# A cross-attention kernel: two copies between partition halves, issued per head pair by ScalarE right behind its casts instead of by SyncE

## The chip, the cores and the metric

The kernel runs on one core of one Trainium2 chip. The metric is device time in microseconds (us); lower is better.

## What is computed

Two layers of cross attention, one after the other, in float32: 2 batches of 2048 rows of 512 features, 128 context tokens of 1024 features, 16 heads of 64. Each layer is this, cut to what matters:

```python
q = hidden_states @ Wq ; k = encoder_hidden_states @ Wk ; v = encoder_hidden_states @ Wv
logits = jnp.einsum('bhqd,bhkd->bhqk', q, k) * scale      # per head, 64 deep
logits = logits + col_bias[None, None, :, :]              # masks at four token columns
probs = jax.nn.softmax(logits, axis=-1)
out = jnp.einsum('bhqk,bhkd->bhqd', probs, v)
out = out.transpose(0, 2, 1, 3).reshape(B, HW, HEADS * HEAD_DIM)
return out @ Wo + bo + residual
```

## The kernel before

Every float32 matrix is split into a high part and a low part of type fp32r, and a product is made of three matmuls: high by high, low by high, high by low. Everything lies transposed, features on the 128 partitions and 512 rows of x along the free axis.

The work is cut into 16 chunks of 512 rows (8 for each layer), and each chunk into 8 head pairs, so 128 pairs k = 0 to 127. After a start-up, in which the first layer's keys and values are made, a loop over steps k (the list STEPS, 138 of them) works on several pairs at once. In step k TensorE does, in this order: logits_a(k+1) (2 matmuls, L578), logits_b(k) (2, L591), probs_v(k-1) (4, L604), the output projection of an earlier pair in two parts (12, L620), and project_q(k+3) (12, L555); every fourth step has the row sums too (denominators, L612). In the first 8 steps the second layer's keys and values take the place of the output projection (L658, L661).

ScalarE in step k does q_hi(k+2) (two casts of the projected q from PSUM to the tile qa, L737, 64 partitions each), exps(k) (L821), side_maxima(k+1) (four small copies to ident, L744), probs_high(k) (p_hi, L828), copy_o(k-1) (L835), o_high(k-6) (L846), and in some steps a cast of a weight slice (L856) or of an x tile (L749). GpSimd makes p_lo from probs and p_hi (probs_low, L1141), and VectorE makes qb, the low part of q (q_lo, L946), block and full maxima, and sums.

The logits of a head are 64 deep in the high part. Partitions 64 to 95 of qa and of qb carry copies of q's high part: dup_q(k) issues them as two DMAs, qa's lower 32 rows to qa[64:96] (L448) and qa's rows 32 to 63 to qb[64:96] (L450). logits_a(k) waits for the first (dupa_in), logits_b(k) for the second (dupb_in). qa, qb and the logits' PSUM tiles have two buffers each, so that the copies of pair k may not be written before the matmuls of pair k-2 have read the tiles (lga_done for qa, lg_done for qb). q's PSUM tile has one buffer: project_q(k+3) waits until q_hi(k+2) and q_lo(k+2) have read it.

All DMAs of the loop are issued by SyncE (SP), in one program order: a transfer stands behind the waits of those ahead of it. In a step that order is dup_q(k+2), max_row(k+1) (the row of maxima to qb, L457), spread (L475), loads and stores of x, weight slices, rows_of (four transfers, L466), load_res, and at the change of a batch load_ext, load_k and load_v (L352, L341, L362).

Of the kernel before, what the change touches and what calls it, by code (L numbers as in the profile page):

```python
# [5 lines left out]
F32 = mybir.dt.float32  # L6
# [11 lines left out]
def two_cross_attentions(nc, xT, ctxT, masks, Wk0, Wk1, Wv0, Wv1, Wq0, Wq1, Wo, bo, idx, yT):  # L18
# [7 lines left out]
    D = 64  # L26
# [10 lines left out]
    EXT = 96  # L37
    R = P - EXT
    HALF = D // 2
# [18 lines left out]
    with ExitStack() as ctx:  # L58
        def sb(name, shape, dt):
            return ctx.enter_context(nc.sbuf_tensor(name, shape, dt))  # L60

        def sem(name):
            return ctx.enter_context(nc.semaphore(name))
# [15 lines left out]
        qa = sb("qa", [P, 2, 2, Q], F32R)  # L79
        qb = sb("qb", [P, 2, 2, Q], F32R)  # L80
# [100 lines left out]
        qhi_done = sem("qhi_done")  # L181
        qlo_done = sem("qlo_done")
        dupa_in = [sem(f"dupa_in{i}") for i in range(2)]
        dupb_in = [sem(f"dupb_in{i}") for i in range(2)]
        lga_done = sem("lga_done")
# [5 lines left out]
        lg_done = sem("lg_done")  # L191
# [57 lines left out]
        def need(eng, s, count):  # L249
            if count > 0:  # L250
                eng.wait_ge(s, count)

        def ok(k):
            return 0 <= k < LAST
# [7 lines left out]
        def q_bank(k):  # L262
            return out_ps if k == 1 else q_ps
# [34 lines left out]
        def _(sp):  # L298
# [15 lines left out]
            def load_x(c, t):  # L314

                if c:
                    low_x(sp, c - 1, t)
                src, col = x_source(c)
                if c >= NCH:
                    sp.wait_ge(y_out[t], 16 * (c - NCH + 1))  # L320
                sp.dma_start(x_f[:, t, :], src[t * P:(t + 1) * P, col:col + Q]).then_inc(x_in[t], 16)
# [8 lines left out]
            def load_k(c, half, dst):  # L330
                l, b = c // NCH, c // CPB % B
                ms = slice(half * 4, half * 4 + 4)

                if l:
                    sp.wait_ge(k1_out, 16 * K_STORES)
                else:
                    sp.wait_ge(k_out, 16 * K_STORES)
                need(sp, lg_done, 2 * (PAIRS * (c - 1) + 4 * half + 4))
                low, done = (slice(0, HALF), ka_in) if dst is ka else (slice(HALF, D), kb_in)
                for k_d, rows, at in ((kh_d, slice(0, D), 0), (kl_d, low, D)):  # L340
                    sp.dma_start(dst[at:at + rows.stop - rows.start, :, ms, :].rearrange("d h m t -> d h (m t)").bitcast(F32),  # L341
                                 k_d[l, :, b, ms, :].rearrange("(h d) m t -> d h (m t)", h=2)[rows, :, :])\
                      .then_inc(done[half], 16)
# [38 lines left out]
            def load_slice(n):  # L382

                if n < 2:
                    sp.wait_ge(k1_out, 16 * K_STORES)
                need(sp, sl_lo, n - WBUF + 1)
                sp.dma_start(w_st[:, n % WBUF, :, :], slice_source(n)).then_inc(sl_in[n % WBUF], 16)
# [27 lines left out]
            def load_group(g):  # L415

                if g == 0:
                    sp.wait_ge(w_lo_done, 16)
                need(sp, g_lo_done, g)
                sp.dma_start(g_f, (Wk1 if g < 4 else Wv1)[g % 4, :, :, :].rearrange("p k n -> p (k n)")).then_inc(g_in, 16)  # L420

            def store_group(g):
                if g < 4:
                    sp.wait_ge(g_kept, g + 1)
                    for to, part in ((kh_d, g_out[0]), (kl_d, g_out[1])):
                        sp.dma_start(to[1, :, :, 2 * g:2 * g + 2, :].rearrange("p b m t -> p b (m t)"),
                                     part.rearrange("p (b n) -> p b n", b=B))\
                          .then_inc(k1_out, 16)
                else:
                    cols = slice(512 * (g - 4), 512 * (g - 3))  # L430
                    sp.wait_ge(g_kept, g + 1)
                    sp.dma_start(v_d[B:2 * B, :, cols].rearrange("b t n -> t b n"),
                                 g_v[g % 2].rearrange("t b h s d -> t b (h s d)").bitcast(F32)).then_inc(v1_out[g % 2], 16)
# [6 lines left out]
                load_sup(0, buf)  # L440
            load_group(0)

            def dup_q(k):
                buf = k % 2

                sp.wait_ge(qhi_done, 2 * k + 2)
                need(sp, lga_done, 2 * (k - 2) + 2)
                sp.dma_start(qa[D:EXT, buf, :, :].bitcast(F32), qa[0:HALF, buf, :, :].bitcast(F32)).then_inc(dupa_in[buf], 16)  # L448
                need(sp, lg_done, 2 * (k - 2) + 2)
                sp.dma_start(qb[D:EXT, buf, :, :].bitcast(F32), qa[HALF:D, buf, :, :].bitcast(F32)).then_inc(dupb_in[buf], 16)  # L450

            def max_row(k):
                buf = k % 2

                sp.wait_ge(mrow_done, k + 1)
                need(sp, lg_done, 2 * (k - 2) + 2)
                sp.dma_start(qb[EXT:EXT + 1, buf, :, :].rearrange("p h (b q) -> p (h b) q", q=32).bitcast(F32),  # L457
                             mrow[:, buf, :].bitcast(F32)).then_inc(mrow_in[buf], 16)
# [9 lines left out]
            def spread(k):  # L468
                i, n = k % 4, k // 4

                if k < 4:
                    sp.wait_ge(v_out, 16)
                sp.wait_ge(row_in, 64 * (n + 1))
                need(sp, on_done, k - BBUF + 1)
                sp.dma_start(bc[:, k % BBUF, :], rows_d[n % 2, 2 * i:2 * i + 2, :, :].rearrange("h r q -> (h r) q")  # L475
                             .unsqueeze(1).to_broadcast([8, 16, Q]))\
                  .then_inc(bc_in[k % BBUF], 16)


            load_k(0, 0, ka)  # L480
            dup_q(0)
            load_k(0, 0, kb)
            dup_q(1)
            load_k(0, 1, ka)
            max_row(0)
            load_k(0, 1, kb)
            for k in STEPS:
                if k + 1 < GROUPS:
                    load_group(k + 1)
                if ok(k + 2):  # L490
                    dup_q(k + 2)
                if ok(k + 1):
                    max_row(k + 1)
                if 0 <= k - NORM + 1 < LAST - 4:
                    spread(k - NORM + 1)
                if k == LAST + 1:
                    for j in range(LAST - 4, LAST):
                        spread(j)
                c, s = k // PAIRS, k % PAIRS
                if k == 0:  # L500
                    sp.wait_ge(v_done, 4)
                    sp.dma_start(v_d[1, :, :], v_s.rearrange("t h s d -> t (h s d)").bitcast(F32)).then_inc(v_out, 16)
                if 0 < k <= GROUPS:
                    store_group(k - 1)
                if k + 2 in SLICE_OF:
                    load_slice(SLICE_OF[k + 2])
                if k >= 0 and c < TOTAL - 1:
                    if s < XT:
                        load_x(c + 1, s)
                    if s in (5, 6):  # L510
                        load_sup(c + 1, s - 5)
                u = k - UNIT - 1
                if u >= 0 and u % PAIRS >= 4:
                    store_y(u)
                if k > 0 and k <= LAST and k % 4 == 0:
                    rows_of(k // 4 - 1)
                if PAIRS <= k < LAST and s < XT:
                    load_res(c - 1, s)

                for half, new, at in ((0, c + 1, s - 4), (1, c, s)):  # L520
                    if k >= 0 and 0 < new < TOTAL and new % CPB == 0 and 0 <= at < 3:
                        if at == 0 and new == NCH:
                            load_ext(new, half)
                        if at < 2:
                            load_k(new, half, (ka, kb)[at])
                        else:
                            load_v(new, half)
                if LAST - 4 <= k < LAST:
                    load_res(TOTAL - 1, s - 4)
# [192 lines left out]
        def _(act):  # L722
# [8 lines left out]
            def q_hi(k):  # L731
                buf = k % 2
                act.wait_ge(q_done, k + 1)
                need(act, lga_done, 2 * (k - 2) + 2)
                need(act, dupb_in[buf], 16 * (k // 2))
                for h in range(2):
                    nc.scalar.copy(qa[0:D, buf, h, :], q_bank(k)[h * D:(h + 1) * D, :]).then_inc(qhi_done, 1)  # L737


            def side_maxima(k):  # L740
# [41 lines left out]
            def group_keep(g):  # L782
# [7 lines left out]
                else:  # L790
# [3 lines left out]
                    if g >= 6:  # L794
                        act.wait_ge(v1_out[g % 2], 16)
                    nc.scalar.copy(g_v[g % 2][:, :, :, 0, :], out_ps[:, :].rearrange("t (b h d) -> t b h d", b=B, d=D))\
                      .then_inc(v1_hi_done, 1)

            q_hi(0)
            q_hi(1)  # L800
            group_high(0)
            side_maxima(0)
# [388 lines left out]
```

## Time and profile before

| | |
|---|---|
| median of 3 runs | 1070.47 us (1066.31 to 1071.01) |
| the profiled execution | 1069.37 us, of which its span is 1067.6 us |
| TensorE busy | 1040.7 us (97%) |
| VectorE, ScalarE, GpSimd busy | 871.6, 860.3 and 763.0 us |

The span runs from the first instruction to the last. The profile puts DMA-issuing instructions on a queue of their own beside the engine that issues them (SPq, ACTq); they don't count as busy time of the engine.

### The profile page before, as it was taken

How to read it: one execution, taken by the hardware profiler on the slowest of the kernel's cores; microseconds unless marked ns; L12 is line 12 of the kernel's file. 1: busy time of each engine (PE TensorE's matmuls, PEld its weight loads, DVE VectorE, ACT ScalarE, POOL GpSimd, SP SyncE). 2: the span in 40 equal slices, each digit the busy share in tenths (PEclk: the TensorE clock that was granted, in tenths of full speed). 3: DMA queues.
4: the chain of work that ended last, by engine and by line, in shares of the span. 5: the costliest groups of instructions: out<-in, count | busy, mean ns of one | idle time of the engine just before them, and what ended most of it. 6: DMA issues, size and time to landing. Idle time of an engine off the chain costs nothing.

```text
span 1067.6 us, 17561 instructions
## 1 busy us (share of the span) xinstructions
PE 1040.7 (97%) x4832; PEld 866.2 (81%) x4832; DVE 871.6 (82%) x1273; ACT 860.3 (81%) x1674; POOL 763.0 (71%) x603
## 2 busy tenths in 40 slices
PE   6999999999999999999999999999999999999998
PEld 6889977888887788888877888888887888888867
DVE  8767877888888888888887888888887888888873
ACT  5567879988888888898888889888887888888861
POOL 2004459977786868788887989887876778687683
PEclk9999999999999999999999999999999999999999
DMA  7966656363556545354566655453647444353532
GB/s 275 338 198 210 201 156 183 95 185 83 169 142 169 145 115 159 95 170 120 168 181 177 177 138 168 116 168 82 182 133 182 121 140 132 113 155 90 143 123 100
DMA packets 101648, 165.37 MB, mean 155 GB/s; under 512 B 34192, under 2 KB 40496, under 8 KB 100400
## 3 DMA queue, kind: packets, MB, share of 16 engines
q1 hardware_dynamic: 101216, 164.22, 53.3%
q8 instruction: 41, 0.67, 0.3%
q14 instruction: 55, 0.45, 0.1%
q10 hardware_dynamic: 336, 0.02, 0.0%
HBM read 103.83 MB, written 26.28 MB: 122 GB/s over the span
## 4 chain that ended last, share of the span: by engine, by line
PE 86%; DMA 5%; SPq 3%; DVE 2%; ACT 2%; issue 1%; POOL 0%; ACTq 0%; POOLq 0%
PE bank L555 30%; PE bank L620 29%; PE bank L604 10%; PE lg_pair L578 5%; PE lg_pair L591 5%; DMA qa<-qa 3%; PE bank L661 2%; PE bank L658 2%; PE lg_pair L620 2%; DMA o_f<-Wk 1%; DMA res<-Wv 1%; SPq L341 1%; SPq L466 1%; ACT probs L821 0%; SPq L305 0%
## 5 line engine op out<-in xcount | busy, mean ns | idle before, releaser
L1141 POOL TENSOR_TENSOR p_lo<-probs,p_hi 128x512 fp32r<-128x512 f32 x256 | 326.1, 1294 | 176.5 <-ACT p_hi L828 176.0
L953 DVE TRANSPOSE_TENSOR_REDUCE mred<-lg_pair 128x32 f32<-128x1024 f32 x128 | 160.0, 1250 | 97.1 <-PE lg_pair L578 97.1
L737 ACT CAST qa<-bank 64x512 fp32r<-64x512 f32 x256 | 148.9, 581 | 111.7 <-PE bank L555 106.6
L1116 POOL TENSOR_TENSOR o_f<-o_f,bc 128x512 f32<-128x512 f32 x128 | 166.9, 1304 | 92.6 <-DMA bc<-rows_d 91.0
L620 PE MATMUL bank<-o_hi,wo_hi 128*128 128x512 f32 x488 | 194.3, 398 | 0.0
L620 PE MATMUL bank<-o_lo,wo_hi 128*128 128x512 f32 x488 | 191.5, 392 | 0.0
L620 PE MATMUL bank<-o_hi,wo_lo 128*128 128x512 f32 x488 | 191.2, 392 | 0.0
L1050 DVE TENSOR_TENSOR o_f<-bank,o_f 64x512 f32<-64x512 f32 x256 | 173.5, 678 | 17.8 <-ACT o_f L835 1.2
L946 DVE TENSOR_TENSOR qb<-bank,qa 64x512 fp32r<-64x512 f32 x256 | 171.3, 669 | 8.3 <-ACT qa L737 4.3
L1123 POOL TENSOR_TENSOR o_lo<-o_f,o_hi 128x512 fp32r<-128x512 f32 x124 | 162.1, 1308 | 6.7 <-DMA v_d<-o_lo 3.5
L835 ACT COPY o_f<-bank 64x512 f32<-64x512 f32 x256 | 149.2, 583 | 9.3 <-POOL o_lo L1123 3.1
L1036 DVE TRANSPOSE_TENSOR_REDUCE dsum<-probs 128x32 f32<-128x1024 f32 x128 | 152.4, 1191 | 0.8 <-ACT probs L821 0.6
L828 ACT CAST p_hi<-probs 128x512 fp32r<-128x512 f32 x256 | 146.2, 619 | 3.4 <-PE bank L604 0.3
L821 ACT ACTIVATE probs<-lg_pair 128x1024 f32<-128x1024 f32 x128 | 131.4, 1027 | 13.6 <-PE lg_pair L591 8.2
L555 PE MATMUL bank<-x_hi,wq_hi 128*128 128x512 f32 x512 | 137.9, 391 | 2.0 <-DVE qb L946 2.0
L555 PE MATMUL bank<-x_hi,wq_lo 128*128 128x512 f32 x512 | 137.0, 390 | 0.0
L555 PE MATMUL bank<-x_lo,wq_hi 128*128 128x512 f32 x512 | 136.9, 390 | 0.0
L744 ACT COPY ident<-mred 32x32 f32<-32x32 f32 x512 | 124.0, 242 | 12.6 <-DVE mred L953 3.2
L555 PEld LDWEIGHTS bank<-x_hi,wq_hi 128*128 128x128 f32 x512 | 95.5, 188 | 22.1 <-issue 2.5
L555 PEld LDWEIGHTS bank<-x_hi,wq_lo 128*128 128x128 f32 x512 | 96.2, 188 | 20.3
L555 PEld LDWEIGHTS bank<-x_lo,wq_hi 128*128 128x128 f32 x512 | 96.1, 188 | 19.9
L620 PEld LDWEIGHTS bank<-o_lo,wo_hi 128*128 128x128 f32 x488 | 92.2, 189 | 19.6
(150 smaller groups left out, 1633.7 us busy)
## 6 DMA issues: line engine op xcount, KB each, us to landing
bc<-rows_d SPq DMA_DIRECT2D x128, 256.0 KB
qa<-qa SPq DMA_DIRECT2D x128, 128.0 KB, 2.7
qb<-qa SPq DMA_DIRECT2D x128, 128.0 KB, 2.5
x_f<-x_d SPq DMA_DIRECT2D x36, 256.0 KB, 4.2
x_f<-xT SPq DMA_DIRECT2D x32, 256.0 KB, 4.3
res<-xT SPq DMA_DIRECT2D x32, 256.0 KB, 4.7
x_d<-res SPq DMA_DIRECT2D x32, 256.0 KB, 4.4
res<-x_d SPq DMA_DIRECT2D x28, 256.0 KB, 4.5
```

Of the source, the lines that this page charges most:

```text
L555: mm = pe.matmul(q_bank(k)[:, :], wt[:, i, t, :], xx[:, c % 2, t, :], start=(n == 0), stop=(n == 3 * XT - 1))
L620: mm = pe.matmul(out_bank(u)[:, :], wt[:, hf, t, kk, :], oo[:, 4 * hf + kk, :], start=(kk == 0 and n == 0), stop=(kk == 3 and n == 2))
L737: nc.scalar.copy(qa[0:D, buf, h, :], q_bank(k)[h * D:(h + 1) * D, :]).then_inc(qhi_done, 1)
L828: nc.scalar.copy(p_hi[:, h, :], probs[:, h, :]).then_inc(phi_done, 1)
L835: nc.scalar.copy(o_f[h * D:(h + 1) * D, k % OBUF, :], pv_ps[h][D:P, :]).then_inc(olo_done, 1)
L946: nc.vector.tensor_tensor(qb[0:D, buf, h, :], q_bank(k)[h * D:(h + 1) * D, :], qa[0:D, buf, h, :], ALU.subtract).then_inc(qlo_done, 1)
L953: nc.vector.tensor_reduce(mred[:, buf, :], lg_pair[buf][:, :].rearrange("p (b q) -> p b q", q=32), AX_X, ALU.max, apply_transpose=True).th ...
L1036: nc.vector.tensor_reduce(dsum[:, k // 4 % 2, 32 * (k % 4):32 * (k % 4) + 32], probs[:, :, :].rearrange("p h (b q) -> p (h b) q", q=32), A ...
L1050: nc.vector.tensor_tensor(rows, pv_ps[h][0:D, :], rows, ALU.add).then_inc(oun_done, 1)
L1116: nc.gpsimd.tensor_tensor(o_f[:, k % OBUF, :], o_f[:, k % OBUF, :], bc[:, k % BBUF, :], ALU.mult).then_inc(on_done, 1)
L1123: nc.gpsimd.tensor_tensor(o_lo[:, i, :], o_f[:, k % OBUF, :], o_hi[:, i, :], ALU.subtract).then_inc(o_done, 1)
L1141: nc.gpsimd.tensor_tensor(p_lo[:, h, :], probs[:, h, :], p_hi[:, h, :], ALU.subtract).then_inc(plo_done, 1)
```

## The change

The function dup_q and its calls leave SyncE's program. The two DMAs are issued by ScalarE at the end of q_hi(k), behind the two casts. ScalarE first waits until its own two casts are complete (qhi_done), then issues the copy to qa, then waits for logits_b of pair k-2 (lg_done) and issues the copy to qb. The wait for lga_done that dup_q had stands already ahead of the casts in q_hi.

```diff
-            def dup_q(k):
-                buf = k % 2
-
-                sp.wait_ge(qhi_done, 2 * k + 2)
-                need(sp, lga_done, 2 * (k - 2) + 2)
-                sp.dma_start(qa[D:EXT, buf, :, :].bitcast(F32), qa[0:HALF, buf, :, :].bitcast(F32)).then_inc(dupa_in[buf], 16)
-                need(sp, lg_done, 2 * (k - 2) + 2)
-                sp.dma_start(qb[D:EXT, buf, :, :].bitcast(F32), qa[HALF:D, buf, :, :].bitcast(F32)).then_inc(dupb_in[buf], 16)
-
...
             load_k(0, 0, ka)
-            dup_q(0)
             load_k(0, 0, kb)
-            dup_q(1)
             load_k(0, 1, ka)
...
-                if ok(k + 2):
-                    dup_q(k + 2)
...
                 for h in range(2):
                     nc.scalar.copy(qa[0:D, buf, h, :], q_bank(k)[h * D:(h + 1) * D, :]).then_inc(qhi_done, 1)
+                act.wait_ge(qhi_done, 2 * k + 2)
+                act.dma_start(qa[D:EXT, buf, :, :].bitcast(F32), qa[0:HALF, buf, :, :].bitcast(F32)).then_inc(dupa_in[buf], 16)
+                need(act, lg_done, 2 * (k - 2) + 2)
+                act.dma_start(qb[D:EXT, buf, :, :].bitcast(F32), qa[HALF:D, buf, :, :].bitcast(F32)).then_inc(dupb_in[buf], 16)
```

ScalarE, a step of the steady loop without an x tile or a slice. Before (waits are in brackets, lines are those of each kernel's own file):

```order
L737 CAST qa<-bank 64x512 [waits dupb_in1,lga_done,q_done]
L737 CAST qa<-bank 64x512
L821 ACTIVATE probs<-lg_pair 128x1024 [waits lg_done,plo_done,ds_done]
L744 COPY ident<-mred 32x32 [waits m_all_done,mred_done]
L744 COPY ident<-mred 32x32 x3
L828 CAST p_hi<-probs 128x512 [waits p_done,pv_done]
```

ScalarE, the same step, in the changed kernel:

```order
L724 CAST qa<-bank 64x512 [waits dupb_in1,lga_done,q_done]
L724 CAST qa<-bank 64x512
L726 DMA qa<-qa 32x1024 [waits qhi_done]
L728 DMA qb<-qa 32x1024 [waits lg_done]
L812 ACTIVATE probs<-lg_pair 128x1024 [waits lg_done,plo_done,ds_done]
L735 COPY ident<-mred 32x32 [waits m_all_done,mred_done]
L735 COPY ident<-mred 32x32 x3
L819 CAST p_hi<-probs 128x512 [waits p_done,pv_done]
```

Two DMAs now stand between the casts of q and the exponential; the rest of the step keeps its order.

SyncE where the keys of the next batch are loaded, at the change of layer (kh_d and kl_d are the keys in DRAM), before:

```order
L341 DMA ka<-kh_d 64x2x512 [waits lg_done,k1_out]
L341 DMA ka<-kl_d 32x2x512
L448 DMA qa<-qa 32x1024 [waits lga_done,qhi_done]
L450 DMA qb<-qa 32x1024 [waits lg_done]
L457 DMA qb<-tok 1x32x32 [waits lg_done,mrow_done]
L475 DMA bc<-rows_d 128x1x512 [waits on_done,row_in]
L387 DMA w_st<-Wq 128x512 [waits sl_lo]
L327 DMA qa<-sup_d 4x2x512 [waits lga_done]
L341 DMA kb<-kh_d 64x2x512 [waits lg_done,k1_out]
```

SyncE at the same place in the changed kernel:

```order
L341 DMA ka<-kh_d 64x2x512 [waits lg_done,k1_out]
L341 DMA ka<-kl_d 32x2x512
L448 DMA qb<-tok 1x32x32 [waits lg_done,mrow_done]
L466 DMA bc<-rows_d 128x1x512 [waits on_done,row_in]
L387 DMA w_st<-Wq 128x512 [waits sl_lo]
L327 DMA qa<-sup_d 4x2x512 [waits lga_done]
L341 DMA kb<-kh_d 64x2x512 [waits lg_done,k1_out]
```

The two copies no longer stand behind the key loads, and the row of maxima (L448 of the changed file, L457 before) follows those loads directly.

## Rows read from the trace of the kernel before

**Rows 1.** The page's chain that ended last, by engine and by line.
```profile
PE 86%; DMA 5%; SPq 3%; DVE 2%; ACT 2%; issue 1%; POOL 0%; ACTq 0%; POOLq 0%
```

**Rows 2.** Waits of TensorE: line, releaser, total us, times, longest.
```profile
PE lg_pair L578 <- DMA qa<-qa: 8.5, 6, 1.8
PE bank L676 <- DVE o_lo L973: 8.4, 1, 8.4
...
PE bank L604 <- POOL p_lo L1141: 0.3, 1, 0.3
```

**Rows 3.** ScalarE in order of time, one step: start, us, [idle before].
```profile
603.38 1.19 ACT L737 CAST qa<-bank 64x512 fp32r<-64x512 f32 x2 [0.80 <-PE bank L555]
604.59 1.03 ACT L821 ACTIVATE probs<-lg_pair 128x1024 f32<-128x1024 f32 x1
605.51 1.04 ACT L744 COPY ident<-mred 32x32 f32<-32x32 f32 x4
...
610.63 1.19 ACT L737 CAST qa<-bank 64x512 fp32r<-64x512 f32 x2 [0.53 <-PE bank L555]
611.84 1.03 ACT L821 ACTIVATE probs<-lg_pair 128x1024 f32<-128x1024 f32 x1
```

**Rows 4.** Waits of ScalarE between 186 and 1019 us.
```profile
ACT qa L737 <- PE bank L555: 91.4, 111, 2.4
ACT probs L821 <- PE lg_pair L591: 8.2, 5, 2.4
```

**Rows 5.** Casts of q in order of time: two early ones, then one chunk (eight steps).
```profile
127.88 1.19 ACT L737 CAST qa<-bank 64x512 fp32r<-64x512 f32 x2 [2.09 <-PE bank L555]
138.19 1.19 ACT L737 CAST qa<-bank 64x512 fp32r<-64x512 f32 x2 [1.70 <-PE bank L555]
...
929.72 1.19 ACT L737 CAST qa<-bank 64x512 fp32r<-64x512 f32 x2 [1.33 <-PE bank L555]
936.97 1.19 ACT L737 CAST qa<-bank 64x512 fp32r<-64x512 f32 x2 [0.54 <-PE bank L555]
...
959.01 1.19 ACT L737 CAST qa<-bank 64x512 fp32r<-64x512 f32 x2 [0.80 <-PE bank L555]
966.26 1.19 ACT L737 CAST qa<-bank 64x512 fp32r<-64x512 f32 x2 [1.05 <-PE bank L555]
...
988.29 1.19 ACT L737 CAST qa<-bank 64x512 fp32r<-64x512 f32 x2 [1.32 <-PE bank L555]
```

**Rows 6.** Issues of the copies by SyncE: min/median/max ns, first and last start.
```profile
L448 SPq DMA_DIRECT2D qa<-qa x128: 513/524/865, 49.8 to 1018.8; - x128
L450 SPq DMA_DIRECT2D qb<-qa x128: 522/582/1413, 50.5 to 1019.4; - x128
```

**Rows 7.** SyncE, GpSimd and TensorE in order of time, the step of rows 3.
```profile
611.84 0.53 SPq L448 DMA_DIRECT2D qa<-qa  x1
612.41 0.59 SPq L450 DMA_DIRECT2D qb<-qa  x1
...
607.35 2.54 POOL L1141 TENSOR_TENSOR p_lo<-probs,p_hi 128x512 fp32r<-128x512 f32 x2 [0.65 <-ACT p_hi L828]
...
611.79 0.62 PE L604 MATMUL bank<-p_lo,vv 128*128 128x512 f32 x2
```

**Rows 8.** ScalarE and SyncE at the start of the program.
```profile
1.24 0.39 ACTq L727 DMA_DIRECT2D w_st<-masks  x1
...
1.26 0.45 SPq L305 DMA_DIRECT2D o_f<-Wk  x1
...
1.67 0.44 ACTq L728 DMA_DIRECT2D bc<-idx  x1
...
2.13 0.45 ACTq L729 DMA_DIRECT2D bo_s<-bo  x1
```

**Rows 9.** ScalarE held by the logits, and the matmuls that released it, near 342 us.
```profile
341.81 0.70 PE L591 MATMUL lg_pair<-qb,kb 128*128 128x512 f32 x2
...
342.63 1.03 ACT L821 ACTIVATE probs<-lg_pair 128x1024 f32<-128x1024 f32 x1 [1.36 <-PE lg_pair L591]
```

**Rows 10.** Waits of ScalarE between 150 and 186 us.
```profile
ACT probs L821 <- POOL p_lo L1141: 1.4, 3, 0.9
```

**Rows 11.** SyncE and TensorE around 580 us, at a change of batch.
```profile
576.05 0.61 SPq L448 DMA_DIRECT2D qa<-qa  x1
...
580.23 0.64 SPq L341 DMA_DIRECT2D kb<-kh_d  x1
580.92 0.59 SPq L341 DMA_DIRECT2D kb<-kl_d  x1
...
580.49 0.73 PE L578 MATMUL lg_pair<-qa,ka 128*128 128x512 f32 x2 [1.84 <-DMA qa<-qa]
...
581.80 0.63 PE L604 MATMUL bank<-p_hi,vv 128*128 128x512 f32 x2
```

**Rows 12.** Busy time, granted clock of TensorE, DMA share, behind a stall.
```profile
819.30:824.00 4.70, 4.70 (x15) 0.64 0.83 172
```

## The prediction

> **What bounds the kernel now.** The page's chain of work comes first: 86% of what ended last is TensorE and 5% is DMA [rows 1]. The waits of TensorE say what there is to win: the matmuls of logits_a waited 8.5 us in all, in 6 places, for the copy to qa, and hardly for anything else once the program is under way (8.4 us are one wait in the start-up) [rows 2]. So TensorE sets the pace, at one step in 7.25 us (casts at 603.38 and 610.63) [rows 3], and the stretches in which it lacks the copies are worth about 0.8% of the time. They are at the changes of batch: SyncE issues the key loads one behind the other at 580.23 and 580.92, and the logits stood 1.84 us for a copy that had been issued late [rows 11].
>
> Next comes the engine that receives the work, ScalarE. In order of time its step is almost closed: casts of q at 603.38, the exponential at 604.59, copies at 605.51, and so on without a gap until the next casts at 610.63, ahead of which it was idle for 0.53 us, waiting for project_q [rows 3]. Over a chunk of eight steps the idle time ahead of the casts is 0.80, three times 1.05, 1.32 and three times 0.53, which is 6.9 us; 0.53 is what remains in a step with one additional cast of an x tile or a slice [rows 5]. Between 186 and 1019 us, which hold 113 casts of q, ScalarE waited 91.4 us for project_q and 8.2 us for the logits, the latter mostly behind the late copies [rows 4]. That is all the room it has: 99.6 us in 113 steps, or 0.88 us each.
>
> **The change, part by part.** *Removed from SyncE:* two issues per pair, 128 of each. SyncE is not what the steady loop waits for, so this is worth nothing but the late copies. At the changes of batch the copies no longer stand behind the loads. If ScalarE had the room, TensorE would win at most its 8.5 us [rows 2]. The row of maxima also goes earlier on SyncE, which nothing waited for.
>
> *Added to ScalarE:* per pair a wait for its own casts, an issue, a wait for logits_b(k-2), and a second issue. The exponential stands behind all of it. The wait for logits_b asks for the very count that the exponential waits for next, and it is met by then, so it adds nothing of its own. The two issues do. SyncE's took 524 and 582 ns in the median [rows 6], and the second started 0.04 us behind the first's end (611.84 + 0.53, then 612.41) [rows 7]. An issue holds up its sequencer, as the starts one behind the other show, so it also holds what stands behind it on ScalarE, here with an engine that the first wait has emptied. The first issue started 0.02 us behind the casts' end (610.63 + 1.19 = 611.82, then 611.84) [rows 3, 7]. Going on behind a released wait took ScalarE 0.12 us (matmuls end at 341.81 + 0.70, exponential at 342.63) [rows 9]. Before, the exponential started 0.02 us behind the casts, ready in the queue [rows 3]. So the delay of everything behind the casts is
>
> 0.02 + 0.55 + 0.04 + 0.58 + 0.12 = 1.3 us per step (a little over the median for the first issue, since some took 0.61, as at 576.05 [rows 11]).
>
> The price of this issue on ScalarE is not in the trace, so it is bounded. From below: the shortest issues on ScalarE's own queue, 0.39 and 0.44 us, for small transfers [rows 8], give 0.39 + 0.44 + 0.18 = 1.01. From above: two issues as long as SyncE's key load, 0.64 us [rows 11], and 0.2 around them, give 1.5. I take 1.3, the row of the same transfer with the same shape.
>
> *What hides it:* ScalarE's idle time, and when that is gone nothing. A step of 7.25 us with 0.53 us idle holds 6.72 us of work, which becomes 8.0; one with 1.05 idle holds 6.2, which becomes 7.5. Both are above TensorE's 7.25 (7.32 on average with the row sums: casts at 959.01 and 988.29, four steps apart [rows 5]). ScalarE becomes the engine that sets the pace, and all its idle time of rows 4 goes into the sum:
>
> steady loop: 113 x 1.3 - 91.4 - 8.2 = 147 - 99.6 = +47 us;
> 150 to 186 us, five steps in which ScalarE had next to no idle time ahead of the casts and only 1.4 us of waits for GpSimd [rows 10]: 5 x 1.3 - 1.4 = +5 us;
> the first eight steps (10.3 us for each, 127.88 to 138.19, with 1.7 us idle ahead of the casts [rows 5]) and the start-up: 0.
>
> The 8.5 us of TensorE are inside this sum, not beside it, as ScalarE's waits behind them are taken off. Sum: +52 us on the profiled execution's own 1069.4, so 1121 us. That execution stands 1.1 us under the median of the runs shown, which changes nothing.
>
> *Who is late next.* The exponential of pair k starts 1.3 us later against the casts. From its start to the end of p_lo took 5.3 us (604.59 to 607.35 + 2.54 = 609.89), and the matmuls that need p_lo stand at 611.79 [rows 3, 7]. Their slack of 1.9 us falls to about 0.6, and is used up after one or two steps by the 0.2 to 0.7 us that ScalarE falls behind in each. So TensorE will stand ahead of the matmuls with p_lo at L604, not for the copies. Is there a loop of waits longer than ScalarE's own step? Exponential to p_lo 5.3, then 26 of the 32 matmuls of a step (those with p_lo, output projection, project_q) at 7.25 / 32 us each, 5.9, casts and issues 2.7: 13.9 us in two steps, against 15.0 to 16.1 for ScalarE alone. No.
>
> *A rule against this reading.* The row shows that SyncE's issues of the copies took 0.55 us each and that its late copies held TensorE [rows 2, 6]. The Trainium skill (Perfetto Trace Analysis, "DMA Optimizations") says that where descriptor generation is the bottleneck, balancing DMAs across the engines that can issue them may help. By it the result would be the faster rival below. And (DMA: Bandwidth & Descriptors, "Issuing engines are not separate DMA queues") it says that issuing from several engines saves only sequencer time, "which is usually small relative to the DMA itself". The sum needs neither: here the sequencer time is weighed against ScalarE's 0.88 us of room.
>
> **The rivals.**
>
> *Faster: the issues cost ScalarE little, and the late copies vanish.* The sum as a function of the delay D per step is 118 D - 101, zero at D = 0.86 us. Under that ScalarE keeps up on average, and with D under 0.53 us it keeps up in every step and TensorE wins its waits: 1069 - 8.5 = 1061 us. For it speaks that all that SyncE was late with is gone, and that the casts are ready long before logits_a. Against it: the smallest issues seen on ScalarE's queue already make 1.01. Chance 0.06.
>
> *No change: D near 0.86.* It asks for issues of 0.34 us, shorter than any in rows 6 and 8: between 1064 and 1075 us. Chance 0.06.
>
> *Slower by more: TensorE also loses its clock.* Behind a stall of TensorE its granted clock was 0.64 over 4.7 us, partly at the lower of its levels, 1.2 against 2.4 GHz [rows 12], a loss of 4.7 x 0.36 = 1.7 us. TensorE will now stand about 0.45 us in each step, which is its slack against ScalarE. If every second step lost its clock so, two steps would take 2 x 7.32 + 1.7 = 16.3 instead of ScalarE's 15.5, so 0.8 us for each of 59 pairs of steps: +47 on top, 1168 us. Against it: the 1.84 us stall at 580 [rows 11] was followed by matmuls at the usual pace (0.63 us for two, as in the step of rows 7, 0.62). Chance 0.08.
>
> *Slower by more: ScalarE's issues collide with SyncE's.* Two at SyncE's worst, 0.87 and 1.41 [rows 6], would be D = 2.5 and +190 us, but as a mean I see no ground for it: at the start of the program both queues issued at once (1.24 and 1.26) in 0.39 and 0.45 us [rows 8]. A mean of 1.6 gives 118 x 1.6 - 101 = +88, 1157 us. Chance 0.08.
>
> **How the numbers follow.** The likeliest case, ScalarE as the pace with D from 1.01 to 1.5, has a chance of 0.72 (it is the only one that the rows of the same transfer support), and gives 118 x 1.01 - 101 = +18 to +76, 1087 to 1145 us; its value is 1121. The range is to hold the time 8 times in 10: 1085 to 1157, which leaves out faster, no change and the lost clock. A measurement of this kernel can tell about 0.5% from no change, some 5 us. Faster by more than that: 0.06; within it: 0.06; slower: 0.88.
>
> **What the changed kernel's profile would show.** ScalarE's queue has 256 issues of 0.5 to 0.6 us, and the exponential starts 1.3 us after the casts end instead of 0.02. The 91.4 us of waits for project_q ahead of the casts are nearly gone. The wait of L578 for the copies is gone too. TensorE has new waits of about 50 us in all, ahead of L604 for p_lo; a step lasts 7.5 us without and 8.0 with an additional cast. If the exponential starts much under 1 us after the casts, D is wrong and with it the sign may be; if TensorE's clock is under 1.0 through the loop, the third rival holds; if its waits name the copies or the row of maxima, the order of slacks is wrong, not the sum.

## The result and the profile after

| | before | changed |
|---|---|---|
| median | 1068.72 us (4 runs, 1066.31 to 1071.01) | 1147.7 us (4 runs, 1146.65 to 1150.32) |
| ratio to before, 95% interval | | 1.074 [1.0715, 1.0764] |
| span of the profiled execution | 1067.6 us | 1146.5 us |
| TensorE, ScalarE busy | 97%, 81% | 94%, 75% |

The change costs 79 us. The forecast was 1121 us, with a range of 1085 to 1157.

The page's chain that ended last, in the changed kernel, by engine and by line; it answers to [rows 1]:

```profile
ACT 39%; PE 25%; issue 18%; ACTq 12%; DMA 3%; DVE 2%; SPq 1%; POOL 0%; DVEq 0%; POOLq 0%
ACT qa L724 12%; PE bank L542 10%; ACT o_f L826 8%; ACTq L728 6%; PE bank L607 6%; ACTq L726 5%; ACT p_hi L819 5%; ACT o_hi L837 5%; ACT ident L735 4%; ACT probs L812 3%; PE bank L648 2%; PE bank L645 2%; ACT x_hi L740 2%; PE lg_pair L607 1%; PE lg_pair L599 1%
```

TensorE was 86% of the chain, and is 25%. ScalarE's work and its DMA queue, with the "issue" time, in which an engine waits for nothing that the profile shows, have taken its place.

ScalarE in order of time in the changed kernel, two steps with one additional cast each (start, us, [idle before]); they answer to [rows 3]:

```profile
646.33 1.19 ACT L724 CAST qa<-bank 64x512 fp32r<-64x512 f32 x2 [0.27 <-PE bank L542]
647.55 0.51 ACTq L726 DMA_DIRECT2D qa<-qa  x1
648.10 0.69 ACTq L728 DMA_DIRECT2D qb<-qa  x1
648.91 1.03 ACT L812 ACTIVATE probs<-lg_pair 128x1024 f32<-128x1024 f32 x1 [1.40 <-issue]
...
654.44 1.19 ACT L724 CAST qa<-bank 64x512 fp32r<-64x512 f32 x2
655.66 0.52 ACTq L726 DMA_DIRECT2D qa<-qa  x1
656.22 0.60 ACTq L728 DMA_DIRECT2D qb<-qa  x1
656.94 1.03 ACT L812 ACTIVATE probs<-lg_pair 128x1024 f32<-128x1024 f32 x1 [1.31 <-issue]
```

The casts end at 655.63, the first issue starts 0.03 us later, the second 0.04 us behind its end, and the exponential 0.12 us behind that. The exponential starts 1.31 us after the casts, where it was 0.02. The profile calls this idle time "issue": the engine is empty, and its queue is busy with the DMAs. The two issues over the whole kernel (ns min/median/max, first and last start), to be held against [rows 6]:

```profile
L726 ACTq DMA_DIRECT2D qa<-qa x128: 513/514/600, 49.3 to 1096.7; - x128
L728 ACTq DMA_DIRECT2D qb<-qa x128: 514/603/1677, 49.9 to 1097.2; - x128
```

In the median they cost on ScalarE's queue what they cost on SyncE's, to within 0.02 us. Some of the second issues took longer. From 186 us on, 14 of the 17 that took over 0.62 us ran beside an issue of SyncE's, as here:

```profile
936.87 0.40 SPq L373 DMA_DIRECT2D res<-x_d  x1
936.91 1.11 ACTq L728 DMA_DIRECT2D qb<-qa  x1
```

The 16 second issues that overlapped one of SyncE's took 0.90 us in the mean, the other 98 took 0.61. The first issues took 0.51 us either way.

Waits of ScalarE between 186 and 1100 us (line, releaser, total us, times, longest), which answer to [rows 4]:

```profile
ACT probs L812 <- issue: 155.7, 114, 2.4
ACT qa L724 <- PE bank L542: 16.9, 29, 1.9
```

The room of 91.4 us has shrunk to 16.9, and 155.7 / 114 = 1.37 us per step stands in its place; that it is 1.37 and not the usual 1.31 comes almost wholly from the long second issues above. But 16.9 us in 29 places is not zero, and 29 is one step in four. The waits of TensorE in the changed kernel say where that comes from; they answer to [rows 2]:

```profile
PE lg_pair L599 <- ACT probs L812: 36.3, 29, 2.1
PE bank L663 <- DVE o_lo L964: 8.4, 1, 8.4
PE lg_pair L578 <- issue: 7.8, 13, 1.5
PE bank L591 <- DVE o_f L1041: 6.9, 31, 0.6
...
PE lg_pair L565 <- DMA qa<-qa: 1.3, 2, 0.8
...
PE bank L591 <- POOL p_lo L1132: 0.5, 2, 0.3
```

The wait for the copies fell from 8.5 us to 1.3. The new wait is at L599, the row sums (denominators), for the exponential. It is not at L591 for p_lo, where the prediction had put it. One such step, TensorE and ScalarE:

```profile
926.87 1.19 ACT L724 CAST qa<-bank 64x512 fp32r<-64x512 f32 x2
...
928.64 0.60 ACTq L728 DMA_DIRECT2D qb<-qa  x1
...
929.37 1.02 ACT L812 ACTIVATE probs<-lg_pair 128x1024 f32<-128x1024 f32 x1 [1.31 <-issue]
...
930.53 0.38 PE L599 MATMUL lg_pair<-comb,dsum 128*128 128x32 f32 x2 [0.89 <-ACT probs L812]
...
934.03 1.07 PE L542 MATMUL bank<-x_lo,wq_hi 128*128 128x512 f32 x4
935.14 1.19 ACT L724 CAST qa<-bank 64x512 fp32r<-64x512 f32 x2 [0.79 <-PE bank L542]
```

The row sums write over the PSUM tile that the exponential of the same step reads, so they wait for it. The exponential ends at 930.39, the row sums start at 930.53, and behind them in TensorE's order stand half of an output projection and project_q, on which the next casts wait. From casts to casts this is 8.27 us, where ScalarE's own work is 7.5.

The other steps took what had been forecast. Casts of q in order of time, with no additional cast in the first three steps:

```profile
261.44 1.19 ACT L724 CAST qa<-bank 64x512 fp32r<-64x512 f32 x2 [0.28 <-PE bank L542]
268.95 1.19 ACT L724 CAST qa<-bank 64x512 fp32r<-64x512 f32 x2
276.46 1.19 ACT L724 CAST qa<-bank 64x512 fp32r<-64x512 f32 x2
283.97 1.19 ACT L724 CAST qa<-bank 64x512 fp32r<-64x512 f32 x2
292.22 1.19 ACT L724 CAST qa<-bank 64x512 fp32r<-64x512 f32 x2 [0.77 <-PE bank L542]
```

That is 7.51 us per step. With an additional cast it is 8.03, and the fourth step, with the row sums, is 0.75 longer (292.22 - 283.97 = 8.25). TensorE's granted clock held almost everywhere, 0.996 in the mean over the span against 0.997 before. One of the three 30 us stretches with the lowest, from 130, 190 and 940 us, with busy time, granted clock, DMA share and GB/s:

```profile
940.00:970.00 30.00, 27.17 (x108) 0.94 0.46 135
```

### The profile page after: what moved, and what is told of

It reads as the page before. It is cut to its first block, busy times and chain, and to the rows that moved or that the text cites. A ratio compares the mean times of both kernels' runs of the same rounds, so it can differ in the third digit from the quotient of the medians.

```text
span 1146.5 us, 17435 instructions
## 1 busy us (share of the span) xinstructions
PE 1073.0 (94%) x4832; PEld 856.0 (75%) x4832; DVE 863.9 (75%) x1273; ACT 859.3 (75%) x1674; POOL 764.2 (67%) x603
## 4 chain that ended last, share of the span: by engine, by line
ACT 39%; PE 25%; issue 18%; ACTq 12%; DMA 3%; DVE 2%; SPq 1%; POOL 0%; DVEq 0%; POOLq 0%
ACT qa L724 12%; PE bank L542 10%; ACT o_f L826 8%; ACTq L728 6%; PE bank L607 6%; ACTq L726 5%; ACT p_hi L819 5%; ACT o_hi L837 5%; ACT ident L735 4%; ACT probs L812 3%; PE bank L648 2%; PE bank L645 2%; ACT x_hi L740 2%; PE lg_pair L607 1%; PE lg_pair L599 1%
## 5 line engine op out<-in xcount | busy, mean ns | idle before, releaser
L950 DVE TENSOR_REDUCE tok<-ident 32x32 fp32r<-32x128 f32 x128 | 35.0, 274 | 189.5 <-ACT ident L735 189.4
```

## Experiments

**Theory A:** the loss is the time for which ScalarE is held ahead of the exponential, against its idle time; what the prediction's sum lacked is the loop through the row sums. **Rivals:** each copy costs half, wherever it stands (B); the wait for the logits costs (C); draining the engine costs (D); an issue and ScalarE's work exclude each other at any place (E). The expectations for the row sums and for the third issue use the letter B for a rival of their own, which they state. Each ratio is to the kernel before on the same chip, with its 95% interval.

### Row sums later

```diff
-                if k > 0 and k <= LAST and k % 4 == 0:
-                    denominators(k // 4 - 1)
                 if k < GROUPS:
                     project_group(k, range(4, 8))
                 if u >= 0:
                     project_out(u, (2, 3))
+                if k > 0 and k <= LAST and k % 4 == 0:
+                    denominators(k // 4 - 1)
```

> The changed kernel, with TensorE's row sums (every fourth step, held by the exponential because they overwrite its PSUM tile) placed behind the second part of the output projection instead of between the two parts. Theory A: the part of the loss that my sum did not have is a loop of waits, casts of q, two issues, exponential, row sums, project_q, next casts, closed once in four steps. Then 1.36 us of matmuls cover the wait: ScalarE's remaining waits for project_q (16.9 us) fall under 3 us and the time falls by 12 to 17 us, from 1148 to about 1133. Rival B: ScalarE is simply late with everything, and the waits of TensorE only mark where its slack is spent: they move to another place and the time stays within 4 us of 1148.

Measured: 1137.6 us, ratio 1.0651 [1.0612, 1.069] against the changed kernel's 1.074. Waits of TensorE on the whole span, then of ScalarE between 186 and 1060 us:

```profile
PE lg_pair L578 <- issue: 16.0, 20, 3.3
...
PE lg_pair L599 <- ACT probs L812: 3.6, 4, 1.9
```

```profile
ACT qa L724 <- PE bank L542: 2.0, 2, 1.8
```

The two intervals do not overlap. The loop is real: the wait at the row sums fell from 36.3 to 3.6 us, and ScalarE's from 16.9 to 2.0. The time fell by 10 us, a little less than the 12 to 17 expected; TensorE's waits at L578 (logits_b, "issue") doubled from 7.8 to 16.0 us. Why they grew was not tested.

### Only the first copy, only the second copy

In each, one of the two DMAs stays on ScalarE and SyncE keeps a dup_q with the other:

```diff
                 act.wait_ge(qhi_done, 2 * k + 2)
                 act.dma_start(qa[D:EXT, buf, :, :].bitcast(F32), qa[0:HALF, buf, :, :].bitcast(F32)).then_inc(dupa_in[buf], 16)
-                need(act, lg_done, 2 * (k - 2) + 2)
-                act.dma_start(qb[D:EXT, buf, :, :].bitcast(F32), qa[HALF:D, buf, :, :].bitcast(F32)).then_inc(dupb_in[buf], 16)
```

> Only the copy to qa is issued by ScalarE; the one to qb stays with SyncE. Theory A (the loss is the time that ScalarE is held ahead of the exponential, against 0.88 us of room): the delay is 0.02 + 0.52 + 0.12 = 0.66 us, 113 x 0.66 = 75 us against 99.6 us of room, so nothing is lost: 1064 to 1072 us, and ScalarE waits about 0.2 to 0.4 us for project_q per step. Rival B (each copy costs its share, half of the 79 us): 1108 us.

> Only the copy to qb is issued by ScalarE, with its wait for the logits; the copy to qa stays with SyncE. Theory A: the delay is 0.02 + 0.60 + 0.12 = 0.74 us, 84 us against 99.6 of room: 1066 to 1076 us. If the wait for the logits itself held ScalarE (rival C), this kernel would be slower than the one with the first copy alone by far more than the 9 us that 0.08 us per step make at most. Rival B: 1108 us.

Measured: 1083.15 us, ratio 1.0149 [1.0102, 1.0196], with the first copy alone; 1087.56 us, 1.019 [1.0155, 1.0224], with the second. Both expectations of theory A were too low, and rival B's 1108 is too high for both. Rival C falls: the kernel with the wait for the logits is only 4.4 us slower, its exponential starts 0.67 us behind the casts as in the kernel without that wait, and TensorE keeps 10.2 us of waits for late copies to qa (1.0 with the first copy on ScalarE). The second copy's issue, with no other ahead of it, took not 0.60 but 0.52 us in the median:

```profile
L738 ACTq DMA_DIRECT2D qb<-qa x128: 513/520/600, 52.5 to 1039.6; - x128
```

ScalarE in two steps with one additional cast, first copy alone:

```profile
610.40 1.19 ACT L735 CAST qa<-bank 64x512 fp32r<-64x512 f32 x2 [0.27 <-PE bank L553]
612.27 1.03 ACT L821 ACTIVATE probs<-lg_pair 128x1024 f32<-128x1024 f32 x1 [0.69 <-ACT qa L735]
...
617.83 1.19 ACT L735 CAST qa<-bank 64x512 fp32r<-64x512 f32 x2
619.69 1.03 ACT L821 ACTIVATE probs<-lg_pair 128x1024 f32<-128x1024 f32 x1 [0.67 <-ACT qa L735]
625.24 1.19 ACT L735 CAST qa<-bank 64x512 fp32r<-64x512 f32 x2
```

The delay is 0.67 us, as worked out. But the step takes 7.41 to 7.43 us (610.40, 617.83, 625.24) instead of 7.25: it has 0.53 us of room, and the 0.14 us that it lacks are not given back by the lighter steps. Over 186 to 1060 us ScalarE lost 72.1 us to the issue and still waited 31.0 us for project_q, in 64 places:

```profile
ACT probs L821 <- ACT qa L735: 72.1, 107, 0.7
ACT qa L735 <- PE bank L553: 31.0, 64, 1.8
```

The expectation had set 113 delays against the sum of all idle time; the room is that of each step. Step by step against the kernel before, the profiled execution shows it: the 46 steps that had some 0.53 us of idle time took 9.3 us more in all, the 30 with row sums 3.9 us more, and the 31 light ones 0.1 us more, while the six longest steps of before, stalls in them, took 3.0 us less. This also fits that one copy costs 15 us, the other 19, and both together 79: the idle time of a step can hide only one of them.

### First copy alone, row sums later

The two edits above together.

> Only the copy to qa is issued by ScalarE, and the row sums stand behind the second part of the output projection. With the sums at their old place this cost 15 us. Theory A2: idle time does not carry over from light steps to heavy ones, since ScalarE waits for project_q in a light step; the heavy steps (0.53 us of room against 0.67) lose 0.14 us each, about 60 of them, 8 to 10 us, and the row sums the rest. Then the time falls by 4 to 8 us, to 1075 to 1080 us, but not to the 1068 us of before. Rival A1 (all of the 15 us are the row sums): 1066 to 1071 us.

Measured: 1078.67 us, ratio 1.0098 [1.0075, 1.012]. Rival A1 falls, and the time lies where A2 put it. How the 15 us divide is less sure: the intervals of this ratio and of the one with the sums at their old place overlap, so that the medians alone do not show the 5 us of the row sums. The profiled executions do support it: the 46 heavy steps took 8.8 us more than before, where they took 9.3 us more with the sums at their old place, and the 30 steps with row sums took 3.2 us less than before, where they took 3.9 us more.

### Only the wait

```diff
                 act.wait_ge(qhi_done, 2 * k + 2)
-                act.dma_start(qa[D:EXT, buf, :, :].bitcast(F32), qa[0:HALF, buf, :, :].bitcast(F32)).then_inc(dupa_in[buf], 16)
-                need(act, lg_done, 2 * (k - 2) + 2)
-                act.dma_start(qb[D:EXT, buf, :, :].bitcast(F32), qa[HALF:D, buf, :, :].bitcast(F32)).then_inc(dupb_in[buf], 16)
```

> Both copies stay with SyncE; ScalarE only waits, behind its two casts, until they are complete. Theory A: the delay is 0.1 to 0.15 us per step, all of it in ScalarE's idle time: 1067 to 1071 us, same as before. Rival D (draining the engine is what costs, not the issues): well over 1080 us.

Measured: 1069.73 us, ratio 1.001 [0.9992, 1.0028]. One step:

```profile
605.50 1.19 ACT L737 CAST qa<-bank 64x512 fp32r<-64x512 f32 x2 [0.78 <-PE bank L555]
606.73 1.03 ACT L822 ACTIVATE probs<-lg_pair 128x1024 f32<-128x1024 f32 x1
```

The exponential starts 0.04 us behind the casts. Rival D falls: the 1.3 us are the issues, and going on behind this wait costs 0.02 us more than no wait. (Behind an issue, and behind the released wait of [rows 9], it took 0.12 us; why it is less here was not tested.)

### A third issue

```diff
                 act.dma_start(qb[D:EXT, buf, :, :].bitcast(F32), qa[HALF:D, buf, :, :].bitcast(F32)).then_inc(dupb_in[buf], 16)
+                act.dma_start(spare_d[buf, :, :, :], qa[0:HALF, buf, :, :].bitcast(F32)).then_inc(spare_out[buf], 16)
```

The run also has ScalarE wait, ahead of the casts, until the spare copy of two pairs earlier has landed, and unlike the other two the third DMA writes to DRAM.

> The changed kernel with a third issue of the same shape at the same place: the lower 32 rows of qa to a spare DRAM tensor that nothing reads. Theory A: with no room left on ScalarE the time goes up by the whole of the third issue, 0.55 to 0.65 us in each of 117 steps, plus some 0.6 us in every fourth step where the row sums wait: 65 to 90 us on top of 1148, so 1213 to 1238 us. Rival B (the loss comes from something that happens once per step, such as the switch of the issuer, the drain or the order of landing): under 20 us on top.

Measured: 1239.46 us, ratio 1.1611 [1.1574, 1.1649], so 92 us more than the changed kernel, just over the top of the expectation. ScalarE, one step:

```profile
602.97 0.51 ACTq L731 DMA_DIRECT2D qa<-qa  x1
603.52 0.60 ACTq L733 DMA_DIRECT2D qb<-qa  x1
604.16 0.59 ACTq L734 DMA_DIRECT2D spare_d<-qa  x1
604.88 1.03 ACT L818 ACTIVATE probs<-lg_pair 128x1024 f32<-128x1024 f32 x1 [1.94 <-issue]
```

The third issue adds 0.63 us per step (1.94 against 1.31), 117 x 0.63 = 74 us, and TensorE's wait at the row sums went from 36.3 to 58.9 us. TensorE's mean granted clock was 0.986 in this execution, 0.996 in the changed kernel; 1% of 1233 us would be 12 us at most. With that taken off, 80 of the 92 us are left: with no room left the slope is at least the whole issue.

### The copies behind ScalarE's other work

```diff
                 if ok(k):
                     exps(k)
+                if ok(k + 2):
+                    dup_a(k + 2)
                 if ok(k + 1):
                     side_maxima(k + 1)
+                if ok(k + 2):
+                    dup_b(k + 2)
```

dup_a is the wait for the casts and the first DMA, dup_b the wait for the logits and the second; both are gone from q_hi.

> Both copies are issued by ScalarE, but the first stands behind the exponential and the second behind the four small copies of the maxima, each behind work that ScalarE's queue already holds. Theory A: an issue holds only the sequencer, and what was put into the queue ahead of it goes on; 0.52 us lie under the exponential's 1.03 and 0.60 under the copies' 1.04. Then ScalarE keeps up (exponential 0.02 us behind the casts again), the waits for late copies at the changes of batch are gone too, and the time is 1058 to 1067 us, faster than both kernels or the same as before. Rival E (an issue and ScalarE's work exclude each other wherever it stands): the same 1148 us as the changed kernel, within 10.

Measured: 1070.35 us, ratio 1.0016 [0.9995, 1.0037]. One step:

```profile
603.95 1.19 ACT L724 CAST qa<-bank 64x512 fp32r<-64x512 f32 x2 [0.80 <-PE bank L542]
605.17 1.03 ACT L822 ACTIVATE probs<-lg_pair 128x1024 f32<-128x1024 f32 x1
605.17 0.52 ACTq L730 DMA_DIRECT2D qa<-qa  x1
605.88 0.52 ACTq L735 DMA_DIRECT2D qb<-qa  x1
606.09 1.05 ACT L741 COPY ident<-mred 32x32 f32<-32x32 f32 x4
607.16 1.14 ACT L829 CAST p_hi<-probs 128x512 fp32r<-128x512 f32 x2
```

The same two DMAs are issued by the same engine, and the 79 us are gone. The exponential starts with the first issue, and nothing behind it is late. Rival E falls. The hoped-for gain from the late copies did not come: the time is above the 1058 to 1067 us expected, and the same as before. TensorE's wait for the copy to qa fell to 1.9 us, but its wait at logits_b ("issue") rose from 2.3 us in 3 places to 5.4 in 7.

### Where the late copies' 8.5 us went

Three kernels looked for them. In the first, of the kernel before, SyncE's block of key and value loads is a function load_keys(k), called one step later behind the row of maxima; the second does the same to the kernel with the copies behind; the third leaves the copies of the first two pairs to SyncE, between its key loads.

```diff
                 if ok(k + 1):
                     max_row(k + 1)
+                load_keys(k - 1)
```

```diff
             load_k(0, 0, ka)
+            dup_q(0)
             load_k(0, 0, kb)
+            dup_q(1)
```

> The kernel before, both copies with SyncE, with the loads of the next batch's keys and values moved on SyncE from the end of a step to behind the row of maxima of the next step. If the late copies at the changes of batch are worth what TensorE waited for them between 330 and 850 us (6 us), this wins 3 to 8 us without ScalarE: 1061 to 1066 us. If other work sits there anyway, it stays within 2 us of before.

> Both copies issued by ScalarE behind the exponential and the maxima, and SyncE's key loads moved behind the row of maxima of the next step. What that placing still waited for at the changes of batch was the row of maxima behind the loads (logits_b, 3 to 4 us in all); with that gone 1060 to 1066 us. If it stays at 1068 to 1071, the stretches at the changes of batch do not reach the end.

> Both copies issued by ScalarE behind the exponential and the maxima, but those of the first two pairs by SyncE between its key loads, as before. With all copies behind, the steady part from the casts at 165.4 to those at 1015.7 us took 4.4 us less than before (162.9 to 1017.6), and the part ahead of it 2.5 us more, since SyncE's key loads ran ahead of the copies into a full DMA. If that is the reason, the start-up returns to before and the time is 1063 to 1067 us, the fastest so far; if the 2.5 us come from somewhere else in the first steps, it stays at 1068 to 1071 us.

Measured: 1069.56 us, 0.9999 [0.9984, 1.0013]; 1070.32 us, 1.0016 [0.9999, 1.0033]; 1067.74 us, 0.999 [0.9973, 1.0006]. None can be told from before. The first two came out where their expectations put no gain; the third lies between the two ranges of its own. TensorE's waits in the first of them:

```profile
PE bank L608 <- POOL p_lo L1145: 2.9, 4, 0.7
PE lg_pair L582 <- DMA qa<-qa: 2.1, 4, 0.7
```

The wait for the copies fell from 8.5 to 2.1 us, and 2.9 us for p_lo appeared. From the casts near 163 us to those of the last pair this kernel took 2.8 us less than before, the one with the copies behind 4.4 us less, one profiled execution each: less than the waits removed, and within what the runs of one kernel differ by. What takes the rest was not found. In the third, the casts that began the steady part came at 161.7 us instead of 165.4, and its profiled span was 1063.0 us, which agrees with what was supposed of the start-up, in one execution; the medians do not separate it from before.

## Why the prediction came out as it did

**What bounds the kernel, and that ScalarE takes over:** right. TensorE 86% of the chain before, ScalarE with its queue the largest part after. The waits for the copies nearly vanished, 8.5 to 1.3 us, and were of no help. One row was misread: the key loads at 580.23 and 580.92 of [rows 11] come behind the copy in question, which was issued at 576.05. Those ahead of it were issued at 574.66 and 575.37, and it also took 4.4 us to land, where the median was 2.7; the lateness had two parts.

**The delay per step:** 1.3 us was forecast from SyncE's rows, 1.31 is the usual step and 1.37 the mean. Over 118 steps the difference is 118 x 0.07 = 8 us. The terms inside were right (0.03, 0.52, 0.04, 0.60, 0.12), with the second issue sized for standing behind another one: by itself it took 0.52. The lower bound from the small transfers of [rows 8] was not needed. The wait alone proved free, and the third issue bore out the price.

**The step lengths:** right, 7.5 and 8.0 forecast, 7.51 and 8.03 measured.

**"Who is late next":** this step failed. It followed the exponential only to p_lo and found 0.6 us of slack there; it did not follow it to the row sums, the other work that waits for it, in every fourth step. TensorE waited there 36.3 us in 29 places and 0.5 us for p_lo. The answer "No" to whether a loop of waits is longer than ScalarE's own step was wrong for that step: casts 1.2, issues 1.3, exponential 1.0, then row sums, six and twelve matmuls, 8.27 us in all against 7.5 (or 8.0 with an additional cast). ScalarE kept 16.9 us of waits, which the sum had spent. Undoing it gave 10 us.

**The sum.** From the casts at 186.19 us to the last, 831.4 us became 899.0: +68 against the +47 forecast. Of the 21 us more, 8 are the size of the delay, and most of the rest is the row sums, where ScalarE kept 16.9 us of waits. The part ahead of it grew by 10.7 us (from 48.52 to 186.19, now 48.08 to 196.47), where the sum had 5 for its last five steps and 0 for the start-up and the first eight steps. The five steps took 6.7 us more and the part ahead of them 4.0 more. The idle time of [rows 5] was not there in each of the first eight: the casts at 96.83 and 107.46 had none ahead of them before. And TensorE stood 2.5 us for the keys at the first pair, where before it had stood 1.1 us for the copy. What each of these is worth was not tested.

All these misses point the same way, so the forecast was 27 us too low, a third of what the change costs. The likeliest case had its top at 1145 us, just under the 1147.7 measured. That the range held the time is in part luck: its top came from another case, that of issues which collide.

**The way of summing** was sound only because the delay, 1.31 to 1.37 us, was as large as the room of the lightest usual steps, 1.32 or 1.33 us [rows 5], and above that of all others. With half of it, the same sum foretold no loss, and the chip showed 15 us. So the point at which the sum was said to turn, 0.86 us, was wrong: the kernel with a delay of 0.67 us is already slower by 1.5%.

**The rivals.** Faster and no change: excluded. Collision with SyncE's issues: it happens, in some 14 steps, and makes up about 5 of the 8 us by which the delay was sized too low; it is not the main cost, since the medians of both issues are at SyncE's. The clock: 0.996 in the mean against 0.997 before, about 1 us, so next to nothing.

**The rule of the Trainium skill** (Perfetto Trace Analysis, "DMA Optimizations"), that balancing issues across the engines may help where descriptor generation is the bottleneck: its condition did not hold, since SyncE bounded only a few steps; taking the copies off SyncE, with ScalarE undisturbed, left the time within 0.4% of before.

## What to carry to other kernels

A DMA issue on ScalarE cost its half microsecond in that engine's order. It was hidden where the queue ahead of it held work that was already free to run, or where the engine would have been idle in that step anyway. So put it behind an instruction that has just been released, not between a wait for the engine's own result and the next large operation. Only ScalarE was tried here; for another computing engine look at its own trace. Compare an added delay with the idle time of each step, that with the least idle time first, not with the total, and follow a delayed result to every instruction that waits for it, those of every fourth step too.

## What the hardware showed that was not expected

The issue of one and the same DMA took as long on ScalarE's queue as on SyncE's: 514 against 524 ns for the copy to qa and 603 against 582 for the one to qb, in the median. The 603 belong to the place and not to the copy: right behind another issue the copy to qb took 603 ns (and the third issue there 596), by itself 520, and behind the four small copies 515. From issue to landing the copies took 3.0 us in the median in the changed kernel against 2.7 and 2.5 before, but 2.4 with both behind ScalarE's other work, so that is not a property of ScalarE's queue.

Two issues at the same time, one on either queue, did not always leave each other alone: beside one of SyncE's, ScalarE's second issue took 0.90 us in the mean instead of 0.61, and its first 0.51 as ever. What sets the two apart was not tested.

The issue overlapped fully with ScalarE's work that was already in its queue: at 605.17 the exponential and the DMA issue started together, and the four small copies were not delayed.
